# A fused attention and feed-forward layer on 8 cores: the sink column moved from TensorE's accumulation to a VectorE update

**Profile.** The page is one execution under the profiler, slowest core; times in us unless marked ns, Lnnn a source line. Parts: engine busy times, 40 slices in busy tenths (PEclk is TensorE's granted clock), DMA queues, the critical chain, the costliest instruction groups (busy, mean ns, idle before and its releaser), DMA issues.

```text
span 453.2 us, 5195 instructions; the slowest of 8 cores (447.0 to 453.2 us)
## 1 busy us (share of the span) xinstructions
PE 373.5 (82%) x1872; PEld 159.8 (35%) x1909; DVE 206.3 (46%) x343; ACT 105.6 (23%) x119; POOL 22.7 (5%) x46
## 2 busy tenths in 40 slices
PE   0745999999978568889999999999977878999992
PEld 0211333333433123334444444444432334333430
DVE  7000133333499900003554554553668535676774
ACT  0203200000000048952211211112142332434232
POOL 8400000000000000010000000000020000000000
PEclk9999999999899969999999999999985559999998
DMA  8999200000000020033112112121156001232323
GB/s 121 165 161 169 43 0 0 1 0 1 0 1 1 0 93 1 0 58 108 48 46 95 46 58 82 48 78 63 48 87 99 2 0 45 95 131 104 139 94 140
DMA packets 11018, 28.01 MB, mean 62 GB/s; under 512 B 1904, under 2 KB 3056, under 8 KB 10992
## 3 DMA queue, kind: packets, MB, share of 16 engines
q0 software_dynamic: 5600, 10.26, 14.5%
q1 hardware_dynamic: 5392, 17.41, 10.7%
HBM read 28.98 MB, written 8.39 MB: 82 GB/s over the span
## 4 chain that ended last, share of the span: by engine, by line
issue 38%; PEld 25%; DVE 10%; PEldq 10%; DMA 8%; POOL 3%; DVEq 3%; ACT 2%; ACTq 0%; POOLq 0%
DMA Ke<-PTsink 8%; PEld pv L466 6%; PEld pq L467 5%; PEld pv L378 5%; PEld pq L523 4%; DVE mcols L595 3%; PEldq L532 2%; DVE modd L599 2%; PEldq L442 2%; PEld pq L468 1%; PEldq L469 1%; DVE modd L600 1%; PEld ptb L506 1%; POOL AR L275 1%; PEldq L499 1%
## 5 line engine op out<-in xcount | busy, mean ns | idle before, releaser
L468 PE MATMUL pq<-Vh,AR 128*128 128x512 bf16 x255 | 96.8, 380 | 1.2
L467 PE MATMUL pq<-Vh,AR 128*128 128x512 bf16 x241 | 90.8, 377 | 0.0
L523 PE MATMUL pq<-Vh,AR 128*128 128x512 bf16 x249 | 60.7, 384 | 6.4 <-issue 5.2
L378 PE MATMUL pv<-AR 128*128 128x512 bf16 x250 | 57.5, 379 | 4.5 <-issue 3.5
L588 DVE TENSOR_TENSOR Vh<-pv,X1f 128x1024 bf16<-128x1024 f32 x16 | 19.6, 1226 | 83.6 <-PEq L382 83.6
L466 PE MATMUL pv<-Vh,AR 128*128 128x1 bf16 x256 | 42.0, 164 | 6.4 <-DVEq L642 4.4
L466 PEld LDWEIGHTS pv<-Vh,AR 128*128 128x128 bf16 x256 | 25.0, 98 | 42.5 <-issue 13.7
L523 PEld LDWEIGHTS pq<-Vh,AR 128*128 128x128 bf16 x256 | 24.1, 99 | 39.9 <-issue 14.3
L378 PEld LDWEIGHTS pv<-AR 128*128 128x128 bf16 x256 | 23.9, 97 | 38.1 <-issue 11.7
L641 DVE RECIPROCAL smalls<-pv 128x1 f32<-128x1 f32 x16 | 2.7, 168 | 71.5 <-PEq L469 71.5
L467 PEld LDWEIGHTS pq<-Vh,AR 128*128 128x128 bf16 x256 | 24.5, 96 | 29.0
(11 more groups left out here) (138 smaller groups left out, 455.7 us busy)
## 6 DMA issues: line engine op xcount, KB each, us to landing
xs<-x SPq DMA_DIRECT2D x16, 512.0 KB, 3.2
out<-o1s SPq DMA_DIRECT2D x15, 512.0 KB, 2.7
AR<-xT POOLq DMA_DIRECT2D x7, 512.0 KB, 20.7
AR<-wvT POOLq DMA_DIRECT2D x8, 256.0 KB, 31.5
Vh<-WT POOLq DMA_DIRECT2D x8, 256.0 KB, 7.3
AR<-wqkT POOLq DMA_DIRECT2D x8, 64.5 KB, 16.2
X1f<-bvb SPq DMA_DIRECT2D x1, 512.0 KB, 3.5
AR<-xT POOLq DMA_DIRECT2D x2, 256.0 KB, 8.6
```

Of the source, the lines that this page charges most:

```text
L378: ins = te.matmul(pv[tt % 2][:, n0:n1], XT[:, c * S + tt * 128: c * S + (tt + 1) * 128], wvb[:, c * D + n0: c * D + n1], start=(c == 0), s ...
L467: te.matmul(PO[j % 2][:, 0:512], lhs, r1_, start=first, stop=last)
L468: te.matmul(PO[j % 2][:, 512:1024], lhs, r2_, start=first, stop=last)
L523: te.matmul(FO[j % 2][:, n0:n1], X1T[:, c * S + j * 128: c * S + (j + 1) * 128], WeffT[:, c * D + n0: c * D + n1], start=(c == 0), stop=False)
```

**Old kernel.**

| what | value |
|---|---|
| median of 2 runs (lowest, highest) | 466.49 us (457.01, 475.96) |
| the profiled execution: its own time, its span | 454.76 us, 453.2 us |
| spans of the 8 cores | 447.0 to 453.2 us |
| busy share of the span, PE / DVE / ACT / POOL | 82% / 46% / 23% / 5% |
| GB/s in the slices of 11.3 us from 11 to 45 us | 165, 161, 169 |
| L588, VectorE adds 128x1024 from PSUM, mean of 16 | 1226 ns |
| granted TensorE clock, stretch 154 to 166 us | 0.72 of full speed |
| granted TensorE clock, stretch 203 to 332 us | 1.00 of full speed |
| granted TensorE clock, stretch 332 to 390 us | 0.68 of full speed |

**Task.**

```python
q = jnp.einsum('bsd,pd->bsp', x, w_q) + b_q          # p = 129
k = jnp.einsum('bsd,pd->bsp', x, w_k) + b_k
v = jnp.einsum('bsd,ed->bse', x, w_v) + b_v
k_full = concat([k_0, k], axis=1); v_full = concat([v_0, v], axis=1)
attn = softmax(einsum('bqp,bkp->bqk', q, k_full))
out = einsum('bqk,bkd->bqd', attn, v_full)
x1 = layernorm(x + (x + out))
x2 = layernorm(x1 + x1 @ (W + up_aux @ lora_up @ lora_down @ down_aux).T + b)
```

**Change tried.** The seventeenth chunk goes out of TensorE's accumulation. `v_0` is loaded into all 128 partitions of `Vs` (128x1024, converted to bf16 on the way, where it was 1x1024), and VectorE, ahead of the reciprocal, multiplies it by the sink's exponential of each query and adds it to the tile in PSUM, and adds the exponential to the row sum. The sink's exponentials are no longer transposed and stored, so TensorE's transpose waits for VectorE's pack of the maxima and not for ScalarE's exponential. In the last score tile VectorE no longer starts on the first half while the second is made; the small operations that worked on 14 columns between the two reductions, and then on 2 columns, work once on 16 columns after them.

```diff
-                g.dma_start(Vs[0:1, 0:D], v0r_d[:, :]).then_inc(dg, 16)
+                g.dma_start(Vs[:, 0:D], v0r_d[:, :]).then_inc(dg, 16)
...
                 sy.dma_start(Qe2[1:2, :], packTf[0:16, :]).then_inc(dlp, 16)
-                sy.dma_start(PTsink[0:1, :], packTf[16:32, :]).then_inc(dlp, 16)
...
-                        if j == NT - 1 and n == 1:
-                            te.drain(fusable=True).then_inc(t, 1)
                     te.drain(fusable=True).then_inc(t, 1)
-                te.wait_ge(sc, SC_PSINK)
+                te.wait_ge(v, V_PACK)
                 te.wait_ge(dsy, DSY_PRO)
-                te.matmul(pv[0][0:32, 0:128], packf[:, :], idf[:, :],
+                te.matmul(pv[0][0:16, 0:128], packf[:, 0:16], idf[:, :],
                           is_transpose=True, start=True, stop=True)
...
-                    for c in range(NT + 1):
-                        first, last = (c == 0), (c == NT)
-                        if c < NT:
...
-                        else:
-                            lhs = PTsink[:, j * 128:(j + 1) * 128]
-                            r1_ = Vs[:, 0:512]
-                            r2_ = Vs[:, 512:1024]
-                            r3_ = Vs[:, D:VW]
+                    for c in range(NT):
+                        first, last = (c == 0), (c == NT - 1)
...
-                    elif j < NT - 1:
-                        ve.wait_ge(t, T_SAF(j))
+                    else:
...
-                        ve.wait_ge(t, T_SA15H)
-                        ve.reduce_max(modd[:, 14:15], pv[0][:, :], axis=AX)
-                        ... (five small operations on columns 0 to 13)
-                        ve.wait_ge(t, T_SAF(j))
-                        ve.reduce_max(modd[:, 15:16], pv[1][:, :],
-                                      axis=AX).then_inc(v, 1)
...
+                ve.tensor_tensor(mcols[:, :], mcols[:, :], ssink[:, :], OP.max)
                 ve.drain()
+                ve.tensor_scalar_mul(negmb[:, :], mcols[:, :], -1.0)
                 ve.drain()
+                ve.tensor_tensor(psd[:, :], ssink[:, :], negmb[:, :], OP.add)
+                ve.tensor_copy(packf[:, 0:16], negmb[:, :])
                 ve.drain().then_inc(v, 1)
...
                 def p6a_head(j):
                     p = j % 2
                     ve.wait_ge(t, TC(j))
+                    if j == 0:
+                        ve.wait_ge(sc, SC_PSINK)
+                    ve.scalar_tensor_tensor(PO[p][:, :], Vs[:, 0:D],
+                                            packf[:, 16 + j:17 + j],
+                                            PO[p][:, :], OP.mult, OP.add)
+                    ve.tensor_tensor(PL[p][:, 0:1], PL[p][:, 0:1],
+                                     packf[:, 16 + j:17 + j], OP.add)
+                    ve.drain()
                     ve.reciprocal(rls[p], PL[p][:, 0:1])
                     ve.drain().then_inc(v, 1)
```

More of the change, by code:

```diff
@@ L28 @@
 T_SA0 = 20
-T_SA15H = 36
-T_SAF = lambda j: T_SA0 + j + 1 if j < NT - 1 else 37
-T_PACKT = 38
+T_PACKT = 37
 V_ONES = 1
@@ L157 @@
 SCD_OUT = lambda j: _SCD_OUT[j]
-DLP_PACKT = 32
+DLP_PACKT = 16
 DGP_ALL = 64
@@ L172, in build_nc @@
     k0e_d = nc.dram_tensor("k0e", [1, 1], F32, kind="ExternalInput")
-    v0r_d = nc.dram_tensor("v0r", [1, D], F32, kind="ExternalInput")
+    v0r_d = nc.dram_tensor("v0r", [128, D], F32, kind="ExternalInput")
     WT_d = nc.dram_tensor("WT", [D, D], F32, kind="ExternalInput")
@@ L453, in _ @@
                         te.wait_ge(v, VC_RL(j - 2))
-                    for c in range(NT + 1):
-                        first, last = (c == 0), (c == NT)
-                        if c < NT:
[L457 to L460, removed]
-                        else:
-                            lhs = PTsink[:, j * 128:(j + 1) * 128]
-                            r1_ = Vs[:, 0:512]
-                            r2_ = Vs[:, 512:1024]
-                            r3_ = Vs[:, D:VW]
+                    for c in range(NT):
+                        first, last = (c == 0), (c == NT - 1)
+                        lhs = PT[:, c * S + j * 128: c * S + (j + 1) * 128]
+                        r1_ = Vh[:, c * VW: c * VW + 512]
+                        r2_ = Vh[:, c * VW + 512: c * VW + 1024]
+                        r3_ = Vh[:, c * VW + D: c * VW + VW]
                         te.matmul(PL[j % 2][:, 0:1], lhs, r3_, start=first, stop=last)
@@ L592, in _ @@
                 for j in range(NT):
+                    ve.wait_ge(t, T_SA0 + j + 1)
                     if j % 2 == 0:
-                        ve.wait_ge(t, T_SAF(j))
                         ve.reduce_max(mcols[:, j:j + 1], pq[:, :], axis=AX).then_inc(v, 1)
-                    elif j < NT - 1:
-                        ve.wait_ge(t, T_SAF(j))
+                    else:
                         jo = j // 2
@@ L622, in _ @@
                 ve.drain()
-                ve.tensor_tensor(mcols[:, 15:16], modd[:, 14:15], modd[:, 15:16],
-                                 OP.max)
+                ve.tensor_tensor(bass.AP(mcols, 1, [[NT, 128], [2, 8]]),
+                                 bass.AP(modd, 0, [[NT, 128], [2, 8]]),
+                                 bass.AP(modd, 1, [[NT, 128], [2, 8]]), OP.max)
                 ve.drain()
-                ve.tensor_tensor(mcols[:, 14:16], mcols[:, 14:16],
-                                 ssink[:, 14:16], OP.max)
+                ve.tensor_tensor(mcols[:, :], mcols[:, :], ssink[:, :], OP.max)
@@ L628, in _ @@
                 ve.drain()
-                ve.tensor_scalar_mul(negmb[:, 14:16], mcols[:, 14:16], -1.0)
+                ve.tensor_scalar_mul(negmb[:, :], mcols[:, :], -1.0)
                 ve.drain()
-                ve.tensor_tensor(psd[:, 14:16], ssink[:, 14:16],
-                                 negmb[:, 14:16], OP.add)
-                ve.tensor_copy(packf[:, 14:16], negmb[:, 14:16])
+                ve.tensor_tensor(psd[:, :], ssink[:, :], negmb[:, :], OP.add)
+                ve.tensor_copy(packf[:, 0:16], negmb[:, :])
@@ L634, in _ @@
                 ve.drain().then_inc(v, 1)
                 ve.wait_ge(t, T_PACKT)
-                ve.tensor_copy(packTf[:, :], pv[0][0:32, 0:128]).then_inc(v, 1)
+                ve.tensor_copy(packTf[0:16, :], pv[0][0:16, 0:128]).then_inc(v, 1)
                 def p6a_head(j):
@@ L826 @@
         k0e=np.ascontiguousarray(k0[128:129, None]),
-        v0r=np.ascontiguousarray(v0[None, :]),
+        v0r=np.ascontiguousarray(np.tile(v0[None, :], (128, 1))),
         WT=np.ascontiguousarray(W.T),
```

**Estimate beforehand.** TensorE was taken to bound the output stage, with VectorE next at a tie. Load +1.6, score end -2.5 and output stage -5.8 summed to -6.7 us from 457.0, about 450.5; predicted 451 us, range 445 to 460.

**Outcome.** The kernel now needs 0.69% less time.

The change made the kernel a little faster: 453.54 us (median of 43 runs) against 455.58 us (42 runs), 2.0 us or 0.4%, with a 95% interval of 1.3 to 2.7 us from resampling all of them. The ratio over fast runs alone (those up to 1.5% above the fastest of their kernel), 0.9931 (0.9906 to 0.9955), flatters the change, because those leave out every execution of the kernel after above 453.3 us, 26 of 44. (The 466.49 us of the first table was the mean of 457.01 and 475.96 us; of the 42 runs before, two took over 475 us.)

The account below looks back on a forecast made before the run.

Parts of the forecast that it names:

- The score end: End of the score stage: two reductions and one set of small operations let the transpose start at about 158.5, -2.5 us.
- The load: Ahead of TensorE's first V matmul: loading the sink's value into 128 rows, 256 KB at 165 GB/s, on the path, +1.6 us.
- The output stage: 16 tiles: TensorE saves 7.8 us, VectorE's near tie and open last update cost 2 us, -5.8 us net.
- The building: Weight building behind the output stage: no term of its own, only VectorE's last 1.45 us lying open ahead of it.
- The strongest way to the other side: Output stage: update takes 2.5 us, VectorE's chain 9.1 us a tile, kernel about 468 us; slower by over 2%: 0.10.

**Why the prediction's range held and its terms did not.**

Three words are used below. The weight building is the stretch from VectorE's last reciprocal of a row sum to the first feed-forward matmul. The middle core is the median of the eight; the slowest one is the kernel's time. Spare matmuls are matmuls that nobody reads, put in to keep TensorE busy.

**The outcome and its main cause.** The kernel took 453.5 us for 455.6, 0.4% less. What reaches the end is the end of the score stage, where the transpose comes 2.2 us earlier: with that part alone put back as before, the kernel took 456.0 us, the time of the kernel before (ratio 1.002, 0.998 to 1.005). The rest of the change, which gives TensorE 16 chunks a tile for 17 and was forecast at 5.8 us less 1.6 for the load, is worth almost nothing on the slowest core, for two reasons: VectorE's chain took over as the limit of the output stage, and the clock in the weight building decides how much of what is left reaches the end.

**What is luck.** The forecast was 451 us, 6.7 us off; measured were 2.0. The range of 445 to 460 us held, but the unchanged kernel's 455.6 us lies in it too, so that it held says little of the mechanism. The middle core did gain 5.2 us, near the 6.7, but in the traces 4.0 us of its gain came in the weight building, which the prediction took as unchanged.

**The score end: right.** The prediction took 2.5 us off for the transpose, from the rows of the two reductions and of the exponential. The stretch from the first V matmul to the transpose went from 109.6 to 107.4 us, 2.2 us.

**The load: the term was too large.** Widening the load of `v_0` from 1 to 128 rows was to cost 1.6 us, 256 KB at 165 GB/s, all of it on the path. Over the 16 traced cores with the narrow load the small load queued behind it, which releases the first V matmul, lands at 51.2 us in the mean, over the 48 with the wide one at 51.9: 0.7 us. The first V matmul starts at 52.1 and 52.4 us, 0.3 us later, with a spread of 0.8 to 1.5 us from core to core, so that no cost clear of the spread is shown. On 27 of the 64 cores TensorE idled there no longer than 0.36 us, as it does where it waits for nothing (0.34 us), so a later landing is in part hidden. The prediction read the releaser of a 0.73 us wait as if the whole path hung on it.

**The output stage: this step failed.** The prediction said that VectorE's chain of 7.84 us a tile would tie with TensorE's 7.83, fall behind by about 1 us over the stage and leave 1.45 us open at its end, 5.8 us net. Measured, the stage up to the last reciprocal went from 132.8 to 131.9 us, 0.9 us. TensorE did finish 7.2 us earlier, counted from its first matmul of the stage (by the start of the loads of W, which wait for its last one, 133.2 us before and 126.0 after, core 3). VectorE's lag behind it took that away again:

- A steady tile took VectorE 8.00 us, 0.16 more than reckoned. The update with its small add and drain took 1.43 us, as priced; new are 0.20 us of issue time ahead of it that no longer hide in a wait. TensorE's own tile took 7.86 us. Over 15 tiles that is 2.1 us.
- Only one steady tile was read. The first tile has a 1.28 us table load and the first two a 0.70 us cast each, which lay in VectorE's 1.93 us of slack and now do not. These tiles take 9.8 and 8.5 us, another 2.3 us.
- The last interval between two updates is 8.3 us (a wait for ScalarE in it is 0.77 us for 0.52), another 0.3 us, and behind it the last update itself takes 1.43 us.

That makes 6.1 us, and core 3 shows 6.3: its last reciprocal came 0.4 us ahead of the start of the loads of W before and comes 5.9 us behind it after. Where a chain is at a tie, every operation that sat in its slack counts in full. With the 128x1024 update left out and nothing else, VectorE idled 1.33 us a tile again and the stage fell to 125.8 us.

**The building: not in the prediction at all.** It was taken as unchanged but for the 1.45 us ahead of it. In the middle of the cores it went from 36.7 to 32.6 us. TensorE's clock falls to 1.2 GHz about then, 4 to 14 us behind the last reciprocal in the kernel before and 1 to 3 us ahead of it in the kernel after. On seven cores it now came back 18 to 22 us after the last reciprocal, where in the kernel before it was 27 to 31 on seven and 42 on one. On one core of the traced execution it came back after 43 us, inside the feed-forward stage, and that core ends 7 to 11 us behind the others; 81 of 352 core spans lie in such a group of their own. In 40 of 44 executions there was at least one such core, and it is the kernel's time. So the middle core gained 5.2 us and the slowest 1.9. With TensorE kept busy by spare matmuls through the building, so that the clock never fell in it, the kernel after took 445.8 us and the kernel before 451.0: the spare matmuls are worth 7.7 us to the one and 4.4 to the other on their slowest cores, and the change is worth 5.1 us at a steady clock. Four executions of each are a small sample for a slowest core; the stages of the traces add up to 4.2.

**The lag and the clock.** The two reasons are not independent. Leaving the update out won 6.0 us ahead of the building, and at the clock as it comes 4.7 us went again in it (32.6 to 37.3 us in the middle of the cores; the middle core ended only 2.0 us earlier). At a held clock the building took 32.1 us and the kernel 440.3 us, 5.5 us under the kernel after with spare matmuls. VectorE's lag leaves TensorE idle for 6.3 us in the building, ahead of its third transpose. Filling that gap alone with spare matmuls moved the fall of the clock from about 327 to about 344 us, but the kernel took 453.5 us, the same as unfilled, and its middle core ended 5.2 us later; one core built in 30.4 us and four in 37.9 to 38.7. So the gap is not what makes the late cores. Whether it is what brings the clock back early on the others is not shown: without the update there is no such gap, the clock fell as early (327 to 330 us), and came back at 341 to 365 us, for 347 to 351 on seven cores with the gap.

**The strongest way to the other side** was an update of 2.5 us, twice the price of a plain addition from PSUM. It did not happen, reading and writing PSUM took 1.29 us.

**What stays open.** Why the clock returns on one core 18 us and on the next 43 us after the last reciprocal, with the same instructions, no trace here shows. Taking the 0.20 us of issue time or the table load alone off VectorE's chain was not tried, nor was filling its waits for ScalarE (1.9 us a tile) with work of the next tile.

**What to carry to other kernels.**

When work moves from the engine that bounds a stage to one with slack, add up that engine's whole chain for the stage, its waits for other engines, first tiles and one-time operations included, and call a tie a loss: the receiver's slack hides things that show up only once it is gone. On several cores, read the clock of every core in the sparse stage behind the one that you speed up; if the slowest core is made by a late return to the full clock, a gain ahead of that stage may not reach the end, and measuring both kernels with TensorE kept busy there shows better what the change itself is worth. And where one late core out of eight sets the time, read the middle core beside the slowest.

**What the runs showed of the hardware.**

- The return to 2.4 GHz can take long under real work. Core 4 of the kernel after worked with PE busy 7.26, 8.00 and 7.89 of 10 us in three stretches at 1.2 GHz, while core 3, with the same program, was back late in the first. In the whole the clock was down for 20 to 24 us on seven cores and 44 us on the eighth.
- A clock that was back 18 us after the last reciprocal cost little: the building took 31.8 to 32.2 us, against 31.4 to 32.1 with the clock held by spare matmuls. The shortest building, 30.4 us, was on a core with no spare matmuls in its steps whose clock was down for 3.4 us only; so, by this one core, the spare matmuls take about 1.3 us themselves and the 18 us about as much (an estimate).
- A core whose clock returned inside the feed-forward stage ended 78 to 80 us after the return, in five kernels and on ten cores.
- Spare matmuls made a kernel faster with not one useful instruction less: 0.990 for the kernel before (0.984 to 0.996), and 445.8 for 453.5 us in the kernel after.
- The table load took 1.28 us, and the activation behind it began 0.01 us later (211.34 to 212.62 us, the activation at 212.63). The Trainium skill, ScalarE: Activation LUTs, section "What ACT_TABLE_LOAD costs", adds a drain of about 1.38 us to each; in this case's traces that part does not show.
